# The state-space stage run per sequence, its steps placed among those of the stages before and after it

## The edit

`ORDER` keeps the first stack's lists, which now run for blocks 0 to 11 only until their last turn. From there one fixed list for each engine (`TURN`) holds the end of the first stack (`@b11`), the state-space stage of sequence 0 and 1 (`@m0`, `@m1`) and the whole second stack (`@d0` to `@d3`). The start of TensorE's list, which shows how they are mixed:

```diff
+TURN = {
+    "pe": """
+        P0.1@b11 R1.0@b11 T0.0@m0 V0.0@b11 R1.1@b11 R1.2@b11 V0.1@b11 B0.0@m0 R1.3@b11 D0.0@m0 O0.0@b11 S1.0@b11
+        C0.0@m0 S1.1@b11 X0.0@m0 S0.0@m0 S0.1@m0 P1.0@b11 K0.0@m0 P1.1@b11 V1.0@b11 S0.2@m0 V1.1@b11 Q0.0@m0
+        O0.1@b11 O1.0@b11 O0.0@m0 O1.1@b11 W0.0@b11 W1.0@b11 Z0.0@m0 N0.0@b11 Y0.0@m0 Y0.1@m0 Y0.2@m0 B0.0@b11
+        P0.0@m0 N0.0@m0 F0.0@b11 F0.1@b11 F0.2@b11 D0.0@b11 D0.1@b11 D0.2@b11 T0.0@m1 L0.0@m0 Q0.0@d0 B0.0@m1
+        Q0.1@d0 D0.0@m1 C0.0@m1 Q0.2@d0 X0.0@m1 Q1.0@d0 S0.0@m1 Q1.1@d0 S0.1@m1 S0.2@m1 K0.0@m1 R0.0@d0 Q0.0@m1
+        R0.1@d0 O0.0@m1 S0.0@d0 Z0.0@m1 Y0.0@m1 Y0.1@m1 Y0.2@m1 S0.1@d0 R1.0@d0 P0.0@m1 N0.0@m1 R1.1@d0 Q1.2@d0
...
```

```diff
+            link(pool.tensor_tensor(m_wk, m_wk, m_win[:, M_X:M_X + NCONV].rearrange("p (o n) -> p o n", o=1).to_broadcast([P, M_TAPS, NCONV]),
+                                    ALU.mult))
...
+            def hold(bank, owner, *signals):
+                if bank.name in held and (owner is None or held[bank.name][0] is not owner):
+                    for sem_, value in held[bank.name][1]:
+                        pe.wait_ge(sem_, value)
+                held[bank.name] = (owner, signals)
...
+                if kind == "C":
+
+                    pe.wait_ge(s.m_w, 17)
+                    bank = claim("C", (s.m_bc, m + 1))
+                    for k in range(M_TAPS):
+                        mm(bank[:, 0:S], m_wk[:, k, M_INNER:NCONV], tap(k), start=(k == 0), stop=False)
+                    mm(bank[:, 0:S], m_cb[:, M_INNER:NCONV], upper[0:1, 0:S], start=False).then_inc(s.m_dtf, 1)
+                if kind == "X":
+                    bank = claim("X", (s.m_xs, 2 * m + 1))
+                    for t in range(TS):
+                        o = bank[:, t * M_INNER:(t + 1) * M_INNER]
+                        for k in range(M_TAPS):
+                            mm(o, tap(k, t, P), m_wk[:, k, 0:M_INNER], start=(k == 0), stop=False)
+                        last = mm(o, upper[0:1, 0:P], m_cb[:, 0:M_INNER], start=False)
+                    last.then_inc(s.m_xf, 1)
...
+                if kind == "S":
+
+                    pe.wait_ge(s.m_decay, TS * m + min(i + 1, TS))
+                    bank = claim("S", (s.m_L, 3 * m + i + 1), j=i)
+                    if i < TS:
+                        last = mm(bank[:], strict[:], m_aU[m][i])
+                    else:
+                        mm(bank[:], strict[:], m_a[:, m, 0, :].rearrange("p (h o) -> p h o", o=1).to_broadcast([P, M_HEADS, P]), stop=False)
+                        last = mm(bank[:], ONE, m_aU[m][1], start=False)
+                    last.then_inc(s.m_seg, 1)
...
+                if kind == "Y":
+                    bank = bank_of(m, "Y")
+                    if i == 0:
+
+                        pe.wait_ge(s.m_off, m + 1)
+                        claim("Y", (s.m_g, m + 1))
+                        mm(bank[:], ident[:], m_off[m], stop=False)
+                        pe.wait_ge(s.m_xd, 2 * m + 2)
+                        for g in range(2):
+                            for t in range(TS):
+                                mm(bank[:, g * S + t * P:g * S + (t + 1) * P], m_xd[m][:, t, g * P:(g + 1) * P], ident[:], start=False, stop=False)
+                        pe.wait_ge(s.m_xs, 2 * m + 2)
+                    pe.wait_ge(s.m_M, 3 * m + i + 1)
+                    ku, qu = ((0, 0), (1, 1), (0, 1))[i]
+                    for h in range(M_HEADS):
+                        r = HD * (h % 2)
+                        lo = S * (h // 2) + P * qu
+                        last = mm(bank[r:r + HD, lo:lo + P], m_xdt[m][:, ku, HD * h:HD * (h + 1)], m_M[m][:, i, P * h:P * (h + 1)],
+                                  start=False, stop=(i != 1))
```

```diff
+            pe.wait_ge(s.a_lqk_st, 2)
+            keep_busy(4, ops)
             pe.wait_ge(s.a_lqk_st, 3)
+            keep_busy(2, ops)
...
+                else:
+                    keep_busy(5, ops)
+                    pe.wait_ge(s.a_less, 1)
+                    keep_busy(4, ops)
```

The dummy products at the opening of the second stack, around the state-space stage and before the final turn are gone:

```diff
-                    if u == 0 and j >= 2:
+                    if c is lb and u == 0 and j >= 2:
                         keep_busy(4, ops)
...
-                    if u == 0 and j == 0:
+                    if c is lb and u == 0 and j == 0:
                         keep_busy(8, ops)
```

More of the change, by code:

```diff
@@ L89, in steps, with moves @@
             yield kind, b, TS * b + t, i
+def moves(order):
+    for word in order.split():
+        name, place = word.split("@")
+        yield place[0], name[0], int(place[1:] or 0), int(name[1] if len(name) > 1 else 0), int(name[3:] or 0)
 class Stage:
@@ L377, in build @@
[L377 to L382, removed]
+        m_wk = part(9 * BS + NF * S, [M_TAPS, NCONV])
+        m_tbc = part(9 * BS + NF * S + M_TAPS * NCONV, [S])
+        m_xn = sb("m_xn", [P, B, XP + S])
+        m_ln = [ln_h[:, TS:2 * TS, :], xnT[:, S:2 * S].rearrange("p (t d) -> p t d", t=TS)]
@@ new lines, in build @@
+        m_st, m_mv = [sb(f"m_st{i}", [P, TS, 6]) for i in range(B)], [sb(f"m_mv{i}", [P, TS, 2]) for i in range(B)]
+        m_rstd = [sb(f"m_rstd{i}", [P, TS]) for i in range(B)]
+        m_ms = sb("m_ms", [P, TS])
+        m_v, m_nv, m_r, m_e, m_dt, m_a = [sb(n, [P, B, TS, M_HEADS]) for n in ("m_v", "m_nv", "m_r", "m_e", "m_dt", "m_a")]
+        m_eA = sb("m_eA", [P, M_HEADS])
+        m_tok = xin
+        free = [[rcs[:, i * BS:(i + 1) * BS] for i in range(8)], [part((4 + i) * BS, [BS]) for i in range(4)] + [oT[:, 4 + i, :] for i in range(4)]]
@@ new lines, in build @@
+        m_aU = [f[0:2] for f in free]
+        m_x, m_xdt, m_xd = [[f[i].rearrange("p (t n) -> p t n", t=TS) for f in free] for i in (2, 3, 4)]
+        m_bc = [f[5][0:M_STATE, :].rearrange("p (i t) -> p i t", i=2) for f in free]
+        m_off, m_sz = [[f[i] for f in free] for i in (6, 7)]
+        m_ae = m_sz
+        m_g, m_gg = [[f[i].rearrange("p (g t) -> p g t", g=2) for f in free] for i in (0, 1)]
+        m_M = [wqkv[:, m, 3 * CHUNK:6 * CHUNK].rearrange("p (i n) -> p i n", i=3) for m in range(B)]
@@ L383, in build @@
+        m_scores = [wo[:, m, 4:7, :].rearrange("p i n -> p (i n)") for m in range(B)]
         out_sb = xin
@@ L501, in build_windows @@
                             sp.dma_start(v_win[1][top:top + QB, 0], v_tile[0][P - QB:P, heads]).then_inc(c.v_windows[i], 16)
+                tables(c, consts)
                 load_rows(0)
                 load_whole(0)
[L505 to L520, removed]
+                sp.dma_start(m_wk, a["m_cw"].rearrange("(o k) n -> o k n", o=1).to_broadcast([P, M_TAPS, NCONV])).then_inc(s.m_w, 16)
+                sp.wait_ge(c.tables, 1)
+                load_rows(1)
+                load_whole(1)
+                for u in range(c.N * TS):
+                    build_windows(u)
+                    if u % T == 3 and 2 <= u // T + 2 < c.LAYERS:
+                        sp.wait_ge(c.tables, u // T + 2)
+                        load_rows(u // T + 2)
+                    load_share(u // T, u % T)
+                    if u // T == c.LAYERS - 1:
+                        load_next(c.LAYERS - 1, u % T)
+                sp.wait_ge(c.proj_full, c.N * TS * c.J)
+                next_qkv(1, (0, 1, 2))
+                sp.wait_ge(nxt.tables, 1)
+                next_rows(1)
+                sp.wait_ge(c.xi_ready, c.N)
+                next_o(1, (0, 1))
+                next_w1(1)
+                next_w2(1)
+                next_vec(1)
+            layers(lb, s.lb_c, ld, s.ld_c)
             o_dram = out.rearrange("b (u p) d -> p (b u) d", p=P)
-            sp.wait_ge(s.fin_st, 1)
-            sp.dma_start(o_dram, out_sb[:]).then_inc(s.out_done, 16)
-            sp.wait_ge(s.out_done, 16)
+            for m in range(B):
+                sp.wait_ge(s.fin_st, m + 1)
+                sp.dma_start(o_dram[:, m * TS:(m + 1) * TS], out_sb[:, m * TS:(m + 1) * TS]).then_inc(s.out_done, 16)
+            sp.wait_ge(s.out_done, 16 * B)
         @block.gpsimd
@@ L573, in layers, with edges, first_tables @@
+            def edges():
+                pool.wait_ge(lb.o_full, lb.N * TS * lb.G)
+                for v in v_edge:
+                    pool.memset(v[:, :, 0:HD], 0.0)
+                    pool.memset(v[:, :, HD:HD + 1], 1.0).then_inc(s.ones_set, 1)
+            def first_tables(c, consts):
                 pool.wait_ge(consts, 32)
                 tables(c, 0)
[L575 to L599, removed]
-                        if kind == "t" and b % B == 1 and b // B + 1 < c.LAYERS:
-                            tables(c, b // B + 1)
@@ L625, in _ @@
-            pool.wait_ge(s.m_ssr, T)
-            inverse_root(m_ss[:], 1.0 / M_INNER)
-            layer_norm_factor(4)
-            layers(ld, s.ld_c)
+            layer_norm_factor(1)
+            pool.memset(m_xn[:, :, 0:XP], 0.0).then_inc(s.zeroed, 1)
+            pool.wait_ge(s.m_in, 96)
+            link(pool.tensor_scalar(m_win[:, 0:M_DT], m_win[:, 0:M_DT], 0.5, None, ALU.mult))
```

(178 more changed lines are left out.)

722 lines of the change are left out of this document (428 added, 294 removed).

## The program it belongs to

```python
zxbcdt = einsum('bld,ed->ble', u, in_proj_w)
z, xBC, dt = zxbcdt[..., :256], zxbcdt[..., 256:640], softplus(zxbcdt[..., 640:] + dt_bias)
xp = pad(xBC, ((0, 0), (3, 0), (0, 0)))
xBC = silu(sum(xp[:, k:k + L, :] * conv_w[:, k] for k in range(4)) + conv_b)
x, Bm, Cm = xBC[..., :256], xBC[..., 256:320], xBC[..., 320:]
X, Adt = x * dt[..., None], -exp(A_log) * dt
Lmat = exp(segsum(Adt))                       # within chunks of 64, states carried between them
Y = einsum(C, B, Lmat, X) + exp(cumsum(Adt)) * C @ init_states ... + x * D[:, None]
y = Y * silu(z)
y = y * rsqrt(mean(y * y, -1) + 1e-5) * norm_w
return einsum('bld,ed->ble', y, out_proj_w)
```

## Baseline

| | |
|---|---|
| time, median of 3 | 729.17 us (729.14 to 729.93) |
| profiled execution, its own time | 730.79 us |
| span of its slowest core | 729.0 us |
| busy share: TensorE, VectorE, GpSimd, ScalarE | 91%, 69%, 57%, 55% |
| chain that ended last: TensorE, GpSimd, VectorE | 61%, 14%, 12% |
| weight of the program | 25211 instructions |

### Profiler output for the unedited kernel

One profiled execution on the slowest core, in us unless ns is written; L12 is line 12 of the kernel. 1 busy time (PEld: TensorE's weight loads), 2 busy tenths in 40 slices (PEclk: granted clock), 3 DMA queues, 4 the chain that ended last, 5 costly groups with the idle time before them and its releaser, 6 DMA issues.

```text
span 729.0 us, 25211 instructions; the slowest of 8 cores (723.3 to 729.0 us)
## 1 busy us (share of the span) xinstructions
PE 663.9 (91%) x10430; PEld 483.1 (66%) x10438; DVE 499.6 (69%) x1063; ACT 398.1 (55%) x717; POOL 415.9 (57%) x767
## 2 busy tenths in 40 slices
PE   7898889999999999999999999998797977988976
PEld 5676647666767666767666666766667855666765
DVE  3676577878687868787878787875346554576652
ACT  2674265747475747575756574756346123556552
POOL 3000596868686868677877786775036047646530
PEclk9799999999999999999999999999999799999999
DMA  6300621122223322333232322111030030000000
GB/s 142 109 4 2 161 60 36 45 61 71 73 75 88 92 74 73 90 85 88 75 91 74 103 70 68 48 38 47 2 116 1 1 94 1 1 2 1 1 2 15
DMA packets 35217, 41.58 MB, mean 57 GB/s; under 512 B 6520, under 2 KB 19872, under 8 KB 35104
## 3 DMA queue, kind: packets, MB, share of 16 engines
q1 hardware_dynamic: 34672, 39.91, 20.2%
q10 hardware_dynamic: 432, 0.07, 0.1%
HBM read 22.13 MB, written 0.26 MB: 31 GB/s over the span
## 4 chain that ended last, share of the span: by engine, by line
PE 61%; POOL 14%; DVE 12%; issue 7%; ACT 5%; DMA 1%; DVEq 0%; POOLq 0%; ACTq 0%
PE proj L1153 16%; PE acc L1153 12%; PE sc L1153 11%; PE ops L1153 5%; PE turn L1153 5%; PE turn L1304 4%; POOL rcs L581 3%; POOL rcs L594 3%; PE turn L1354 2%; PE turn L1226 2%; PE turn L1405 2%; DVE a_nmax L896 2%; DVE ssq L947 1%; DVE rcs L953 1%; DVE rcs L954 1%
## 5 line engine op out<-in xcount | busy, mean ns | idle before, releaser
L1153 PE MATMUL proj<-wqkv,hT 128*128 128x512 f32 x336 | 175.5, 611 | 12.2 <-DVE rcs L954 8.5
L581 POOL TENSOR_TENSOR rcs<-rcs 128x512 f32<-128x512 f32 x112 | 142.2, 1275 | 55.4 <-DVE rcs L954 54.9
L690 ACT ACTIVATE region<-proj 128x512 f32<-128x512 f32 x112 | 66.9, 597 | 112.4 <-PE proj L1153 112.1
L594 POOL TENSOR_TENSOR rcs<-rcs,inv 128x512 f32<-128x512 f32 x112 | 115.0, 1045 | 2.5
L947 DVE TENSOR_REDUCE ssq<-region 128x8 f32<-128x512 f32 x112 | 75.8, 677 | 48.6 <-PE turn L1304 26.9
L1304 PE MATMUL turn<-ident,rcs 128*128 128x128 f32 x448 | 66.9, 280 | 10.5 <-POOL rcs L594 6.9
L953 DVE TENSOR_TENSOR rcs<-proj,rots 128x512 f32<-128x512 f32 x112 | 76.3, 681 | 0.0
L954 DVE TENSOR_TENSOR rcs<-proj,rots 128x512 f32<-128x512 f32 x112 | 76.2, 681 | 0.0
L1153 PEld LDWEIGHTS proj<-wqkv,hT 128*128 128x128 f32 x336 | 53.3, 190 | 29.8 <-DVE rcs L954 11.7
L1304 PEld LDWEIGHTS turn<-ident,rcs 128*128 128x128 f32 x448 | 50.8, 143 | 31.0 <-POOL rcs L594 17.0
L1153 PE MATMUL sc<-kT,region 64*32 64x64 f32 (+2 forms) x3392 | 59.4, 225 | 5.1 <-issue 4.9
(11 more groups left out here) (209 smaller groups left out, 1426.4 us busy)
## 6 DMA issues: line engine op xcount, KB each, us to landing
v_win<-v_tile SPq DMA_DIRECT2D x96, 130.0 KB, 2.4
wqkv<-in_L0f_wqkv SPq DMA_DIRECT2D x36, 256.0 KB, 3.2
v_win<-v_tile SPq DMA_DIRECT2D x72, 65.0 KB, 2.1
wo<-in_L0f_wo SPq DMA_DIRECT2D x24, 128.0 KB, 3.7
w<-in_L0f_w SPq DMA_DIRECT2D x6, 341.0 KB
wqkv<-in_L1f_wqkv SPq DMA_DIRECT2D x6, 256.0 KB, 5.4
rows<-in_lb_rows SPq DMA_DIRECT2D x6, 128.0 KB, 4.0
w<-in_L0f_w SPq DMA_DIRECT2D x6, 128.0 KB
```

Source lines behind the costliest of these rows:

```text
L581: pool.tensor_tensor(rc[k % 4], rc[k % 4], rs[k % 4], ALU.add).then_inc(c.summed, 1)
L594: pool.tensor_tensor(v, v, f, ALU.mult).then_inc(c.roped, 1)
L690: act.activation(sq[k % 2], proj[(u * c.J + j) % 2][:], ACT.Square).then_inc(c.sq_ready, 1)
L1153: return pe.matmul(o, l, r, start=start, stop=stop, skip_group_check=True)
```

## Measured

Run time went down by 4.2%.

The changed kernel takes 699.1 us (median of 4, 699.07 to 699.12) against 729.17 us (median of 3, 729.14 to 729.93): ratio 0.9575, 95% interval 0.9551 to 0.9600, so some 30 us less. The forecast was 683 us with a range from 673 to 697: the direction held, the size did not.

What follows compares the result with a forecast made beforehand. The prediction took TensorE's order to set the end: 500.6 + 24.5 + 28 + 114 less 5, written as 666; idle 14 and 4.1 less about 1, minus 1 for warm-up, gave 682; bank waits made it 683 us, range 673 to 697.

Steps and rivals of the forecast that it cites:

- the direction: Whole kernel: the change makes it faster, chance 0.97; within 0.2% 0.01, slower 0.02.
- a chain of small steps: Middle stretch of 59.7 us: bound by small steps through all engines, not one engine; each sequence moves under a neighbouring block.
- TensorE's work and idle time from 500.6 us to the end: From sequence 0's early start onward: TensorE's order sets the end, written as 666 us, with idle time on top.
- I estimate 28 us of TensorE work for both sequences: State-space stage: the rewritten steps need 28 us of TensorE work for both sequences, against 37 before.
- The idle time: Last stage and end: TensorE keeps 14 of 19 us idle, and the end takes 4.1 less about 1.
- 500.6, 24.5, 28 and 114 less 5: Start, rest of first stage, state space, and last stage less some opening dummies, in us; written sum 666.
- The warm-up in the first attention: First attention: added warm-up products save 1 us.
- a stall of the fixed order on the shared banks: Overlapped blocks: queues stop behind late chain steps on both projection banks, losing all 47 us, about 735 us; held unlikely.

## Looking back

### Why the direction was right and the size wrong

**The main cause.** The prediction said that the state-space stage, a chain of small steps, would disappear under its neighbours, and it did. The stage used to stand alone for 59.4 us between the two stacks, as a chain through all engines in which TensorE had 37 us of work and 15.4 us of dummies. Now it runs one sequence at a time under the blocks beside it, where these grow by 15.9 and 11.2 us. That the layout does most of it, and not the rewritten steps, is shown: with the same new steps laid out stage after stage the kernel took 732.8 us, 1.0048 of the time before, against 0.9575 with the overlap. The new stage by itself took 59.7 us on the slowest core. On six cores it took 55, so a few microseconds of the 30 may still be the rewritten steps'. The old steps in the new layout were not tried.

**Where the gain sits.** The prediction added up TensorE's work and idle time from 500.6 us to the end, and in that sum the two halves of the overlap count alike. They are not. With sequence 0 hidden under the last first-stack block and sequence 1 alone, the kernel took 728.1 us, 0.9985 of before. A sequence alone takes 41 us and two side by side 55 to 60, so hiding one saves little. Sequence 1 under the opening of the second stack is worth the remaining 29 us. Its chain takes 40.7 us there as it did alone, and the second stack's first block, which runs beside it, is done at 610.5 us instead of 639.2; after that both kernels need the same. The clock is the smaller part: that opening ran at 0.82 where it now has 1.00, but with dummies and a clock of 0.97 the kernel before took 51.0 us from the second stack's input to its first block's output, against 52.7 at 0.82. Each half is counted in the order tried; the back half without the front was not.

**The step that failed: "I estimate 28 us of TensorE work for both sequences".** The traces give 46 to 49 us for both. The 28 was given without a sum behind it, and it is the term that was mis-sized: a float32 product of 256 columns takes half a microsecond, as two instructions, and the twelve tap and three bias products alone take 8 us a sequence. The price was to be had before, from the old projections on TensorE, where four instructions of 512 columns took 1.96 us, so that a product of 512 columns is near 1 us:

```profile
540.38 1.96 PE L1153 MATMUL proj<-xnT,m_win 128*128 128x512 f32 x4
```

The idle time had been summed well, 17.1 us against 17.5. The addition itself slipped too: 500.6, 24.5, 28 and 114 less 5 make 662, not the 666 that was written, so the terms as given lead to 680 us and not 683. With 46 to 49 in place of 28 they lead to 698 to 701 us. That is a position on the trace, to be held against the span of 696.8 us; the time of that execution, 699.1, holds 2.3 us more around the span, which the sum left out as well. The slip hid 4 us of an error of some 20.

**Work is not time, though.** The sum took each microsecond of TensorE work as one of time. Added work is paid at two thirds or more: with three of the convolution's four taps multiplied twice, 9 us more, the kernel took 705.3 us, 6.1 us more by the ratios. Work taken away was not given back at all: with one tap instead of four, 9 us less, it took 699.9 us (ratio 0.9597, against 0.9575). On the slowest core the clock was 0.56 in a stretch of 15 us where the full kernel has 0.88, and TensorE waited more for other engines. With dummies for half of the removed products the stretch from sequence 0's entry to sequence 1's took 36.0 us on four cores instead of 37.2, and the mean span of all cores fell by 2.2 us, but the slowest core, and with it the time of 699.7 us, did not move measurably. The shares of clock and waits stay open. So nothing here shows that a smaller stage would have met 683 us: these runs suggest that the chain through all engines stands close behind TensorE.

The Trainium skill, "TensorE: Matmul & The Clock Gate", section "What's actually happening", says that throttled is the default state and activity releases it. These traces agree where dummy products were the only edit: in the first attention they raised the granted clock from 0.57 and 0.50 to 1.00.

**The warm-up in the first attention: 1 us allowed, none found.** With those dummy products alone in the old kernel the clock from 15 to 25 us rose from 0.57 and 0.50 to 1.00, and the time was 730.7 us, ratio 0.9999.

**The danger that was named, a stall of the fixed order on the shared banks, did not come.** TensorE is idle for 2.2 of 47.5 us in the first overlapped stretch and for 12.0 of 146.7 in the second. (Losing all 47 us of the overlap again would by that sum be 730 us, not the 735 that was written.)

### What to carry to other kernels

A stage that is a chain of short steps can be hidden under a neighbour. Look for the place where the neighbour would otherwise have to wait for the whole stage: here the opening of the second stack gave 29 us and the end of the first stack next to nothing by itself. Before trusting a sum over the busiest engine, price its products from a row of the same type and size, add the terms up again, and compare trace positions with spans and not with times. Once the waits are filled, a cut of that engine's work may bring nothing, while added work is mostly paid. On eight cores a saving counts only if the slowest core has it.

### What the hardware showed unexpectedly

- A product that contracts over a single row costs as much as a full one: the bias products (1x256) have a mean of 426 ns an instruction, two for each product, against 392 ns for 128x256.
- With less work the clock fell in places: without three of four taps the same four 512-column instructions, now behind a wait of 1.56 us, took 3.58 us instead of 1.98.
- The granted clock in one short stretch differs from core to core in the same execution, 1.00 on core 4 and 0.67 on core 2 with dummies for half of the removed taps, and core 2 took 40.2 us where core 4 took 36.0.
